# An attention and MLP block: PSUM banks split three and one instead of two and two, and a new order of work

**Profile.** How to read it: one execution, slowest core, us unless ns; L and a number is a source line. 1 busy time by engine, 2 the same in 40 slices (tenths; PEclk the granted TensorE clock), 3 DMA queues, 4 the chain that set the end, 5 groups by cost and what they waited for, 6 DMA issues and landing times.

```text
span 2492.2 us, 31801 instructions
## 1 busy us (share of the span) xinstructions
PE 2243.2 (90%) x11856; PEld 708.2 (28%) x11856; DVE 1695.2 (68%) x1460; ACT 1562.2 (63%) x2657; POOL 1852.3 (74%) x529
## 2 busy tenths in 40 slices
PE   5698998999999998999999999898998989899788
PEld 3222332323223232332323223232322323233222
DVE  6765767767676676767676676666667667676765
ACT  2466666757666666666666666666666666666464
POOL 2487979788796987879798796987878798797200
PEclk7799999999999999999999999999999999999999
DMA  3111011111111111111111101212111121101101
GB/s 85 26 43 43 25 36 60 27 60 43 47 30 35 54 41 60 32 34 54 26 60 43 54 24 40 63 26 60 39 41 40 26 60 43 60 8 36 43 1 51
DMA packets 65733, 104.58 MB, mean 42 GB/s; under 512 B 23856, under 2 KB 24624, under 8 KB 65584
## 3 DMA queue, kind: packets, MB, share of 16 engines
q1 hardware_dynamic: 65584, 102.57, 14.4%
HBM read 35.14 MB, written 16.78 MB: 21 GB/s over the span
## 4 chain that ended last, share of the span: by engine, by line
PE 67%; DVE 17%; ACT 11%; issue 4%; POOL 0%; DMA 0%; DVEq 0%; ACTq 0%
PE aux_ps L694 30%; PE pv L694 16%; PE scores_t L694 14%; DVE maxima L570 11%; ACT expo L504 8%; PE scores_q L694 7%; DVE x L546 2%; DVE x L555 2%; ACT aux_ps L449 1%; ACT k_hi L476 1%; DVE exp_sum L334 1%; DVE k_lo L562 1%; DVE q_lo L562 1%; ACT q_hi L476 0%; ACT attended L457 0%
## 5 line engine op out<-in xcount | busy, mean ns | idle before, releaser
L504 ACT ACTIVATE expo<-scores_t 128x512 f32<-128x512 f32 x2048 | 1141.9, 594 | 541.1 <-PE scores_t L694 531.8
L334 POOL TENSOR_TENSOR exp_sum<-exp_sum,expo 128x2048 f32<-128x2048 f32 x300 | 1357.9, 4526 | 61.2 <-ACT expo L504 34.0
L570 DVE TENSOR_REDUCE maxima<-scores_q 128x3 f32<-128x1536 f32 x695 | 1187.0, 1708 | 306.5 <-PE scores_q L694 302.8
L694 PE MATMUL scores_t<-q_stack,k_stack 97*128 97x512 f16 x2048 | 722.6, 389 | 102.5 <-ACT expo L504 76.8
L334 POOL TENSOR_TENSOR exp_sum<-expo 128x2048 f32<-128x2048 f32 x60 | 271.4, 4523 | 394.9 <-ACT expo L504 394.9
L694 PE MATMUL pv<-expo,v_tok 128*32 128x512 f32 x4096 | 550.4, 622 | 0.0
L694 PEld LDWEIGHTS scores_t<-q_stack,k_stack 97*128 97x128 f16 x2048 | 182.5, 97 | 789.5 <-ACT expo L504 460.7
L694 PE MATMUL scores_q<-k_hi,q_hi 32*128 32x512 f16 x2023 | 276.8, 389 | 96.6 <-DVE maxima L570 90.0
L694 PEld LDWEIGHTS scores_q<-k_hi,q_hi 32*128 32x128 f16 x2023 | 74.3, 91 | 370.1 <-issue 347.9
L694 PE MATMUL aux_ps<-pair_sum,mean_ones 128*128 128x512 f32 x256 | 141.6, 637 | 15.3 <-POOL pair_sum L320 13.2
L694 PEld LDWEIGHTS pv<-expo,v_tok 128*32 128x32 f32 x4096 | 89.0, 110 | 195.6 <-issue 145.3
(11 more groups left out here) (91 smaller groups left out, 1921.4 us busy)
## 6 DMA issues: line engine op xcount, KB each, us to landing
x<-in_x_dram SPq DMA_DIRECT2D x16, 1024.0 KB, 4.8
q_stack<-q_hi SPq DMA_DIRECT2D x256, 64.0 KB, 2.0
k_stack<-k_hi SPq DMA_DIRECT2D x256, 64.0 KB, 2.0
y<-in_x_dram SPq DMA_DIRECT2D x16, 1024.0 KB, 5.0
out_dram<-y SPq DMA_DIRECT2D x32, 512.0 KB, 2.8
k_stack<-k_lo SPq DMA_DIRECT2D x128, 64.0 KB, 2.0
q_stack<-q_lo SPq DMA_DIRECT2D x128, 64.0 KB, 2.0
expo<-in_L_conv_W_dram SPq DMA_DIRECT2D x2, 256.0 KB, 4.0
```

Of the source, the lines that this page charges most:

```text
L334: add(exp_sum[:], first, expo[:, t % RING], ALU.add).then_inc(tiles_added, 1)
L504: nc.scalar.activation(expo[:, s % RING, j, :], scores_t[:, (COL_TILES * s + j) % BANKS_T, :], ACT.Exp, scale=SCALE).then_inc(exp_ready, 1)
L570: nc.vector.tensor_reduce(maxima[:, at:at + n], {"q": scores_q, "t": scores_t}[banks][:, 0:n, :], AX.X, ALU.max).then_inc(max_ready, 1)
L694: return nc.tensor.matmul(dst, lhs, rhs, start=start, stop=stop, skip_group_check=True)
```

**Starting point.**

- time before, median of 3 runs: 2495.7 us (2494.34 to 2496.39)
- profiled execution: time, span: 2494.32 us, 2492.2 us
- TensorE matmul (PE) busy: 2243.2 us, 90%
- GpSimd (POOL) busy: 1852.3 us, 74%
- VectorE (DVE) busy: 1695.2 us, 68%
- ScalarE (ACT) busy: 1562.2 us, 63%
- mean granted TensorE clock: 0.972

**Computes.**

```python
res = layernorm(x_tok, norm_w, norm_b)
q = einsum('bsc,hcd->bshd', res, Q_W) + Q_b        # k and v likewise
qk = einsum('bshd,bthd->bhst', q, k) * scale
attn = softmax(qk, axis=-1)
o = einsum('bhst,bthd->bshd', attn, v)
o = einsum('bshd,hdc->bsc', o, O_W) + O_b
o = o + x_tok
m = layernorm(o, ln2_w, ln2_b)
m = gelu(m @ W1.T + b1, approximate=False) @ W2.T + b2
out = m + o
```

**Patch.**

`scores_t` gets three banks instead of two, `aux_ps` one instead of two, and `PLAN` is replaced. The positions of the row maxima (`MAX_AT`) and the groups of three in `scores_q` stay. In the prologue, the groups of maxima that use `scores_t` have three tiles instead of two.

```diff
--- before.py
+++ after.py
@@ -30,11 +30,11 @@
 W_SCALE = 16.0
 SHIFT_UNIT = 16384.0
 RING = 8
-BANKS_T = 2
+BANKS_T = 3
 BANKS_Q = 3
 GROUP = 3
 MAX_AT = ((60, 118), (0, 54))
-AUX = 2
+AUX = 1
 PV_LAG = 2
 EXP_TABLES = "natural_log_exp_and_others"
 POOL_TILES = 7
@@ -45,23 +45,24 @@
 
 
 PLAN = {
-    (0, 1): ["PV0", "PM1_0", "PM1_1"], (1, 2): ["SUM3", "MEAN1_0"], (1, 3): ["ADD0_1", "SQ1_0", "DIV3", "PV1"],
-    (2, 3): ["MEAN1_1", "PV2", "ADD0_2"], (3, 0): ["PS1_0"], (3, 3): ["SQ1_1", "PS1_1", "PV3", "PV4"],
-    (4, 0): ["ADD0_3"], (4, 1): ["O0"], (4, 3): ["VAR1_0", "ADD0_4"], (5, 1): ["PM2_0", "NORM1_0", "ADD0_5", "O1"],
-    (5, 2): ["NORM1_1"], (5, 3): ["VAR1_1", "PV5", "ZHI_0", "ZLO_0"], (6, 1): ["ADD0_6", "O2", "ZLO_1"],
-    (7, 0): ["PV6", "ZHI_1", "O3"], (7, 3): ["PM2_1", "PV7"], (8, 1): ["QK0"], (8, 2): ["SUM0"], (9, 0): ["PV8"],
-    (9, 3): ["PV9", "DIV0"], (10, 1): ["QK1", "PV10"], (10, 3): ["ADD1_1"], (11, 0): ["QK2", "ADD1_2"],
-    (11, 2): ["QK3"], (11, 3): ["ADD1_3"], (12, 1): ["SQ2_0", "MEAN2_0", "PV11"], (12, 2): ["ADD1_4"],
-    (12, 3): ["MEAN2_1", "PV12"], (13, 2): ["JOIN1", "PS2_0", "ADD1_5"], (14, 0): ["PS2_1"], (14, 1): ["PV13"],
-    (14, 2): ["SQ2_1"], (14, 3): ["PV14", "NM1", "ADD1_6"], (15, 0): ["V_0"], (15, 1): ["V_1"], (15, 3): ["PV15"],
-    (16, 2): ["V_2"], (17, 1): ["PV16", "SUM1", "ADD2_1"], (17, 3): ["PV17", "DIV1"], (18, 2): ["V_3", "ADD2_2"],
-    (18, 3): ["VAR2_0"], (19, 0): ["PV18", "ADD2_3", "NORM2_0"], (19, 1): ["VAR2_1"], (19, 3): ["PV19", "NORM2_1"],
-    (20, 1): ["W1_0", "ADD2_4"], (20, 3): ["W1_1"], (21, 1): ["W1_2", "ADD2_5"], (21, 3): ["PV20", "PV21"],
-    (22, 2): ["ADD2_6"], (22, 3): ["W1_3", "GELU"], (23, 0): ["QK4"], (23, 1): ["PV22", "PV23", "W2_0"],
-    (24, 0): ["QK5"], (25, 1): ["PV24", "DIV2", "SUM2"], (25, 3): ["PV25"], (26, 0): ["W2_1"], (26, 2): ["ADD3_1"],
-    (26, 3): ["ADD3_2", "ADD3_3", "W2_2"], (27, 0): ["PV26", "PV27", "ADD3_4"], (27, 2): ["W2_3"], (28, 0): ["QK6"],
-    (28, 2): ["PV28"], (28, 3): ["PV29"], (29, 2): ["ADD3_5"], (30, 0): ["JOIN0"], (30, 1): ["PV30", "NM0"],
-    (30, 3): ["PV31"], (31, 0): ["ADD3_6"], (31, 1): ["QK7"],
+    (0, 0): ["PM1_0", "PM1_1"], (0, 1): ["ADD0_1", "PV0"], (1, 1): ["PS1_0"], (1, 2): ["SUM3"],
+    (1, 3): ["PV1", "DIV3"], (2, 0): ["ADD0_2"], (2, 1): ["MEAN1_0"], (2, 2): ["SQ1_0", "PV2"],
+    (2, 3): ["PV3", "MEAN1_1", "ADD0_3", "PS1_1", "ADD0_4", "PM2_0", "SQ1_1"], (3, 0): ["ADD0_5"],
+    (3, 2): ["PV4", "O0"], (3, 3): ["VAR1_0"], (4, 1): ["ZLO_0"], (4, 3): ["ADD0_6", "NORM1_0", "PV5"],
+    (5, 1): ["O1"], (5, 2): ["VAR1_1"], (5, 3): ["ZHI_0", "NORM1_1"], (6, 0): ["ZHI_1", "PV6", "O2"], (6, 1): ["O3"],
+    (6, 3): ["PV7"], (7, 1): ["ZLO_1"], (7, 3): ["PM2_1"], (8, 0): ["QK0"], (9, 0): ["PV8", "SUM0"], (9, 3): ["PV9"],
+    (10, 1): ["ADD1_1"], (10, 2): ["DIV0", "QK1"], (10, 3): ["PV10", "QK2"], (11, 2): ["ADD1_2", "QK3"],
+    (12, 1): ["PV11", "ADD1_3", "MEAN2_0"], (12, 2): ["PV12", "MEAN2_1"], (13, 2): ["ADD1_4"], (13, 3): ["JOIN1"],
+    (14, 0): ["SQ2_0"], (14, 1): ["PV13"], (14, 3): ["PV14", "NM1", "ADD1_5"],
+    (15, 0): ["ADD1_6", "PS2_0", "SQ2_1", "ADD2_1"], (15, 1): ["PS2_1", "V_0", "ADD2_2"], (15, 2): ["PV15"],
+    (15, 3): ["V_1"], (16, 1): ["PV16"], (16, 2): ["V_2"], (17, 0): ["SUM1"], (18, 0): ["ADD2_3", "PV17", "DIV1"],
+    (18, 2): ["V_3"], (18, 3): ["VAR2_0"], (19, 0): ["ADD2_4", "NORM2_0", "PV18"], (19, 1): ["ADD2_5", "VAR2_1"],
+    (19, 3): ["PV19", "PV20", "NORM2_1", "W1_0"], (20, 2): ["ADD2_6", "W1_1"], (21, 1): ["W1_2"], (21, 3): ["PV21"],
+    (22, 3): ["GELU", "W1_3", "PV22"], (23, 0): ["PV23"], (23, 1): ["W2_0"], (24, 0): ["QK4"],
+    (24, 1): ["ADD3_1", "ADD3_2"], (24, 3): ["W2_1"], (25, 1): ["QK5", "PV24"], (26, 0): ["SUM2", "PV25"],
+    (26, 2): ["ADD3_3"], (26, 3): ["W2_2", "ADD3_4"], (27, 0): ["DIV2"], (27, 1): ["ADD3_5", "W2_3"],
+    (27, 3): ["PV26"], (28, 0): ["PV27"], (28, 1): ["PV28"], (29, 0): ["ADD3_6", "PV29"], (29, 3): ["PV30"],
+    (30, 1): ["JOIN0", "QK6"], (30, 2): ["NM0"], (31, 1): ["QK7"], (31, 3): ["PV31"],
 }
 PRODUCTS = ("V_", "VAR", "QK", "MEAN", "O", "W1", "W2", "SUM", "NM")
 LN1 = ["MEAN1_0", "MEAN1_1", "VAR1_0", "VAR1_1"]
```

**Forecast.** TensorE, busy for 90% of the span, was taken to bound the image steps. From 2495.7 us, 95 us of gain came off and 48 us for the bank and 13 us for prologue and last step went on: 2462 us, range 2400 to 2525.

**After the run.** Change in run time: +2.7%.

The changed kernel takes 2562.65 us (2561.74 to 2566.18, 4 runs) where the kernel before takes 2496.05 us (2494.34 to 2498.08, 4 runs): a ratio of 1.027 (95% interval 1.0251 to 1.0287), 67 us slower. The profiled executions have spans of 2560.5 and 2492.2 us, at almost the same mean granted clock (0.971 and 0.972).

What follows compares the result with a forecast made beforehand.

Steps and rivals of the forecast that it cites:

- What bounds the kernel: Image steps: TensorE bounds them, busy for 90% of the span, its waits few and short.
- The gain: Scores, from the third score bank: 38 us of waits plus 57 us of exposed pipeline, 95 us saved.
- 38 us of waits for exponentials: TensorE waiting for an exponential to free a score bank: half of the 76.8 us goes.
- 57 us of exposed pipeline: Score products, 353 ns each though a chained second costs 0.21 us: a fifth of 290 us goes.
- strongest way to the other side: Tight pairs: VectorE's 1.7 us maximum delays most drains, stalls break TensorE's pipeline; 8 us a step, 2530 us; slower: 0.35.
- the cost of the bank in a full step: Single bank for other products: waits of some 4 us a step, counted as 3, 48 us in 16 steps.
- six tight pairs: Output projection to variance or projection, V to variance, variance to variance, Q/K to maxima's turn: perhaps 0.5 to 1.5 us.
- hold behind a variance product: Single bank after a variance product: held from 1001.38 to 1004.01, 2.6 us, against 1.2 us after an output projection.
- The prologue and the last step: Start and end, where products follow each other: about 13 us more lost to the single bank.

**Why the prediction was wrong.**

The prediction gave 2462 us (2400 to 2525), faster; the kernel took 2562.65 us against 2496.05 us, a ratio of 1.027 (1.0251 to 1.0287).

The main cause: with one bank for all other products, TensorE, which sets the time at 90% busy, waits 145 us for the engines that drain it, where it waited 0.2 us for them before. With two banks for these products in the same new order the waits are gone as well (0.3 us). What comes back against the kernel before is less: 52 us of waits for exponentials, which the third score bank removes (with two such banks in the new order they are 157 to 159 us), and 30 us of busy time in the score products, which other products use up again. Six products of the new order were moved to where the bank is free, a variance product and two MLP products first, then two output projections and a Q/K product: the time fell to 2542.81 and then, with all of them, to 2513.82 us. That is 49 of the 67 us, and the full steps became shorter than before the change (147.9 against 148.6 us). Most of the remainder lies at the end, where the last projections and MLP run with nothing between them: 18.4 us in the changed kernel, 21 us in the one with the six products moved.

Point by point:

- What bounds the kernel was read rightly. TensorE's idle time grew by 61 us (249.0 to 309.9 us), its busy time by 7 us, the span by 68 us.
- The gain was put at 95 us: 38 us of waits for exponentials and 57 us of exposed pipeline in the score products. The score products showed 52 us (76.8 to 24.7 us of waits) and 30 us (722.6 to 692.3 us busy), 13 us less than that. More of the waits went than foreseen. The 30 us did not shorten TensorE's work as a whole, since its other products took 38 us more, 16 us of it the products with the Q weights; the prediction's sum had no term for this, it stood only in its strongest way to the other side ("each stall breaks TensorE's pipeline again").
- The step that failed is the cost of the bank in a full step, "some 4 us a step, of which I count 3, or 48 us in 16 steps". In the fourteen full steps the waits come to 111 us, 7.9 us a step. The six tight pairs of products that the prediction named cost 63.5 us, 4.5 us a step: the 4 us were a fair price for these, and cutting them to 3 had no ground. It missed four more places, 47.7 us, 3.4 us a step: an output projection behind a variance product (17.6 us), the first MLP product behind a variance product (15.6 us), the second product of the MLP's second layer behind a Q/K product (7.7 us), and one Q/K product behind another (6.8 us).
- The hold behind a variance product was taken as 2.6 us from one place. In the step that was read after the change it is 3.5 and 3.8 us at the second layer norm, since a maximum of 1.76 us stands ahead of the normalisation in VectorE's order, and 2.6 us behind the second variance product of the first one, where the maximum is done in time.
- The prologue and the last step were put at 13 us. All that lies outside the fourteen full steps lost 28.7 us, 18.4 us of it behind the last exponential: the twelve projection and MLP products there stand 2.83 us apart for the most part, where two banks had them 1.78 us apart, and the stretch of the four layer norm products takes 14.5 us in place of 9.7 us.
- The prediction's strongest way to the other side, 8 us a step for the bank and 2530 us, had the size of the cost right (7.9 us of waits a step). Its mechanism, a maximum ahead of the drain in most tight pairs, was seen at the second layer norm and not at the first; part of the size comes from the four places that were not named. With 8 us in place of 3 the prediction's own sum gives 2542 us and not 2530 us; the smaller gain (13 us) and the larger loss outside the full steps (16 us) come on top.

The two parts of the change cannot be priced apart. The old order with three banks and one takes 2730.42 us: the exchange costs 236 us there. The new order with two and two takes 2578.74 us: it costs 84 us by itself, and the wait for exponentials doubles there to 159 us. In the new order the exchange is a gain of 16 us. Three banks and two would need nine with the three of `scores_q` and the one of the PV product, one more than any kernel here uses, and were not measured: what the new order would take with neither kind of wait stays open.

**What to carry to other kernels.**

A bank that every product shares costs the time from the end of a product until its last reader is done, wherever less work than that stands between two products: list every neighbouring pair in the order and set the work between them against the hold, rather than looking at the pairs that seem tight. Holds by a chain (logarithm, exponential, normalisation, a maximum in the way: 3.5 us) matter more than plain copies (1.2 us), and stretches without other work, as the end of the kernel, pay in full. An order of work that suits one split of the banks is not neutral for another one, so a split and its order are measured together and in parts.

**What the runs showed of the hardware.**

VectorE's multiplication of two 128x512 f32 tiles takes 0.68 us with one operand in PSUM, beside GpSimd's adds, and 2.36 us on average with both in SBUF; where two of these met two adds of GpSimd (4.5 and 4.8 us) they took 8.96 us, each ending 0.55 us behind an add, and where they met none they took 1.28 us. The Trainium skill, in "SBUF — State Buffer", section "Who interferes with whom", states that a VectorE instruction with two SBUF inputs contends with a GpSimd instruction that reads SBUF. The Trainium skill, in the same page's section "SBUF: two separate sides", states that whichever of the two starts first has the shared pair of ports for its whole length and that the other fully blocks. The trace agrees, with 8.96 against 1.28 us. So a PSUM bank that holds an operand for VectorE is also a way round that contention.

Idle time of TensorE can be paid for twice. In the new order with two banks for the exponentials' scores and one for the other products, a 4 us stretch with 2.32 us of work was followed by 8 us at a granted clock of 0.50 (1.2 GHz), while another with 2.26 us of work was followed by a clock of 1.00. This kernel's mean granted clock was 0.928, against 0.971 with the third score bank, and its busy time 140 us more for the same products.
